# Stage one: a tile's statistics in front of a task's block maxima, and GpSimd's weight casts tied to the same place

**Profiler page.** One profiled execution on the slowest core, in us unless ns is written; L12 is line 12 of the kernel. 1 busy time (PEld: TensorE's weight loads), 2 busy tenths in 40 slices (PEclk: granted clock), 3 DMA queues, 4 the chain that ended last, 5 costly groups with the idle time before them and its releaser, 6 DMA issues.

```text
span 1965.3 us, 29502 instructions; the slowest of 8 cores (1957.7 to 1965.3 us)
## 1 busy us (share of the span) xinstructions
PE 1862.8 (95%) x9142; PEld 876.0 (45%) x9142; DVE 1654.7 (84%) x1907; ACT 785.5 (40%) x991; POOL 400.6 (20%) x356
## 2 busy tenths in 40 slices
PE   6899888889999999999999999999999999999998
PEld 3444334334444444444444444444444444444443
DVE  5799989868878779789716999999999999999986
ACT  4677676655343353454322222222223222223221
POOL 3245456454243242333300000000000000000000
PEclk9999999989999999999999999999999999999999
DMA  9898797776646547456799333333333433343332
GB/s 293 232 259 269 194 255 229 209 193 161 164 122 167 145 107 196 131 118 167 155 188 193 90 102 106 97 88 101 105 89 90 110 105 89 90 104 90 85 88 68
DMA packets 367273, 287.17 MB, mean 146 GB/s; under 512 B 299024, under 2 KB 308240, under 8 KB 366096
## 3 DMA queue, kind: packets, MB, share of 16 engines
q1 hardware_dynamic: 367120, 285.29, 56.1%
HBM read 153.63 MB, written 59.24 MB: 108 GB/s over the span
## 4 chain that ended last, share of the span: by engine, by line
PE 71%; DVE 9%; issue 9%; DMA 6%; ACT 2%; POOL 1%; SPq 1%; DVEq 0%; ACTq 0%; POOLq 0%
PE PS L1471 31%; PE PS L1486 15%; PE PS L1440 8%; PE PS L1451 7%; PE PS L1424 5%; DVE q_am L908 2%; DVE ob L938 2%; PE PS L1314 1%; DVE xf L924 1%; DMA wst<-c1T 1%; PE PS L1370 1%; DMA xa<-x 1%; DMA phi_h<-pq 1%; DVE xf L929 1%; PE PS L1382 1%
## 5 line engine op out<-in xcount | busy, mean ns | idle before, releaser
L1141 ACT ACTIVATE gam<-xf 128x1024 bf16<-128x1024 f32 (+1 forms) x196 | 198.2, 1011 | 531.3 <-DVE xf L924 530.8
L1471 PE MATMUL PS<-wg,xqT 128*128 128x512 bf16 (+1 forms) x1536 | 319.9, 361 | 2.0 <-DVE so L1040 2.0
L1471 PE MATMUL PS<-wu,xqT 128*128 128x512 bf16 (+1 forms) x1536 | 319.9, 361 | 0.0
L929 DVE SCALAR_TENSOR_TENSOR xf<-gam,xf 128x1024 f32<-128x1024 bf16 (+1 forms) x196 | 252.6, 1289 | 35.1 <-ACT gam L1141 34.3
L908 DVE TENSOR_REDUCE q_am<-xf 128x64 f32<-128x1024 f32 (+1 forms) x196 | 227.4, 1160 | 28.1 <-ACT xf L1145 7.2
L938 DVE SCALAR_TENSOR_TENSOR ob<-gam,q_sc 128x1024 bf16<-128x1024 bf16 (+1 forms) x196 | 243.7, 1243 | 2.2 <-DMA wqg_h<-ob 0.2
L924 DVE SCALAR_TENSOR_TENSOR xf<-xf,q_rc 128x1024 f32<-128x1024 f32 (+1 forms) x196 | 240.5, 1227 | 1.9
L1440 PE MATMUL PS<-xn2T,c1T_s 128*128 128x512 bf16 x1024 | 236.2, 386 | 0.1
L934 DVE SCALAR_TENSOR_TENSOR gam<-gam,xf 128x1024 bf16<-128x1024 bf16 (+1 forms) x196 | 229.8, 1172 | 2.4 <-DVE xf L929 0.5
L1486 PE MATMUL PS<-wdA,hqT 128*128 128x512 bf16 x1024 | 228.2, 381 | 0.6 <-DMA hqT<-ob 0.6
L1451 PE MATMUL PS<-c2T_s,hdd 128*128 128x512 bf16 x1024 | 222.5, 379 | 0.3 <-DVE so L1040 0.3
(11 more groups left out here) (93 smaller groups left out, 1861.9 us busy)
## 6 DMA issues: line engine op xcount, KB each, us to landing
xx<-x SPq DMA_DIRECT2D x32, 512.0 KB, 4.8
xf<-x SPq DMA_DIRECT2D x32, 512.0 KB, 4.5
xr<-x SPq DMA_DIRECT2D x32, 512.0 KB, 4.5
out<-xr SPq DMA_DIRECT2D x31, 512.0 KB, 4.1
xa<-x SPq DMA_DIRECT2D x30, 512.0 KB, 5.9
stg<-qkvT SPq DMA_DIRECT2D x24, 512.0 KB, 13.5
xf<-w_gate SPq DMA_DIRECT2D x22, 512.0 KB, 7.5
xf<-w_up SPq DMA_DIRECT2D x22, 512.0 KB, 6.0
```

Of the source, the lines that this page charges most:

```text
L929: v.scalar_tensor_tensor(y_, gam[k % 2][:, 0:w], FLOOR, y_, op.max, op.add).then_inc(S["q_sum"], 1)
L1141: a.activation(gam[k % 2][:, 0:w], xbuf(k)[:, 0:w], AF.Abs, scale=BIG).then_inc(S["q_abs"], 1)
L1471: done = pe.matmul(bank(b0 + j, GB[bi][1]), xqT[t % 3][:, ic, :], wts[bi][:, ic, :], start=(ic == 0), stop=(ic == 7))
```

**Old kernel.**

| what | value |
|---|---|
| median of 3 runs (lowest, highest) | 1970.57 us (1968.42, 2273.64) |
| profiled execution, slowest core | 1966.8 us |
| its span | 1965.3 us |
| TensorE busy / VectorE busy / ScalarE busy / GpSimd busy | 1862.8 / 1654.7 / 785.5 / 400.6 us |
| mean of one, whole span: sum (L929) / div (L924) / diff (L934) / out (L938) | 1289 / 1227 / 1172 / 1243 ns, 196 of each |
| mean of one max (L908) | 1160 ns, 196 of them |

**Reference program.**

```python
xn = _layernorm(x)                       # x: (16, 2048, 1024) f32
s  = attn(xn)                            # RMSNorm, q/k/v, linear attention with phi(t) = exp(-0.5*t*t),
                                         # proj, residual, RMSNorm, conv1 -> gelu -> conv2, residual
g  = silu(ffn(xn))                       # fp4_linear(silu(fp4_linear(x, w_gate)) * fp4_linear(x, w_up), w_down)
x  = x + s * g

def fp4_quant_dequant(x):                # blocks of 16 along the last dim
    xb = x.reshape(shape[:-1] + (shape[-1] // 16, 16))
    scale = jnp.maximum(jnp.max(jnp.abs(xb), axis=-1, keepdims=True) / 6.0, 1e-12)
    xn = xb / scale
    idx = jnp.searchsorted(_MID, jnp.abs(xn))
    return (_GRID[idx] * jnp.sign(xn) * scale).reshape(shape)
```

**Patch.** Where a task's max comes up in the list, at most one cast of GpSimd's and one tile's statistics are put in front of it (`beside`). It is done only if a tile's statistics are wanted or more than one cast is queued. A tile's statistics are wanted from two groups before their old place, and at the latest in front of that tile's own normalization. A GpSimd cast also waits until VectorE has done the quantization step that precedes that place in the list. The loads of the weights follow the casts not yet placed; ScalarE's casts stay where they were.

```diff
--- before.py
+++ after.py
@@ -74,6 +74,10 @@
 def wbefore_in_slot(n):
     had = [j for j in range(n) if wslot(j) == wslot(n)]
     return had[-1] if had else None
+
+
+
+STEP_DONE = {"max": "q_am", "scale": "q_sc", "rcp": "q_rc", "div": "q_y", "sum": "q_sum", "diff": "q_nq", "out": "q_out"}
 
 
 class Pace:
@@ -147,12 +151,42 @@
         self.units = []
         self.held = []
         self.pace = pace
+        self.wanted = []
+        self.casts = []
+        self.uncast = set()
+        self.done = set()
 
     def put(self, what, *of):
         self.units.append((what, *of))
 
     def quant(self, ns):
-        self.put("quant", self.pace.take(ns))
+
+
+        some = []
+        for step in self.pace.take(ns):
+            if step[0] == "max" and (self.wanted or len(self.casts) > 1):
+                self.put("quant", some)
+                some = []
+                self.beside()
+            some.append(step)
+        self.put("quant", some)
+
+    def beside(self):
+        if self.casts:
+            n = self.casts.pop(0)
+            self.put("w_cast", n)
+            self.uncast.discard(n)
+        if self.wanted:
+            t = self.wanted.pop(0)
+            self.put("stats", t)
+            self.done.add(t)
+
+    def cast(self, n):
+        if WJOBS[n][0] == "1":
+            self.put("w_cast", n)
+        else:
+            self.casts.append(n)
+            self.uncast.add(n)
 
     def group(self, what, *of):
 
@@ -163,6 +197,8 @@
             self.held.append(("phi_out", *of))
 
     def turn(self, t):
+        while t in self.wanted:
+            self.beside()
         self.put("norm1", t)
         self.held.append(("turn1", t))
 
@@ -183,9 +219,15 @@
                   (27, 2): (None, None, 31)})
     q_first = {(5, 1): [0], (5, 2): [1, 2], (5, 3): [3], (6, 0): [4], (6, 1): [5], (6, 2): [6, 7]}
     q_later = {(0, 1): 3, (0, 2): 4, (0, 3): 5, (1, 1): 6, (1, 3): 7}
+    want = {}
+    for (t, gi), (_, _, tile) in ahead.items():
+        if tile is not None:
+            want[(4 * t + gi - 2) // 4, (4 * t + gi - 2) % 4] = tile
     nl, nw = 4, 0
     for t in range(4, NT - 4):
         for gi in range(4):
+            if (t, gi) in want:
+                o.wanted.append(want[t, gi])
             o.group("kv"[gi // 2], t, gi % 2)
             o.quant(PA[0])
             if t < 8:
@@ -196,16 +238,14 @@
                 o.group("q", s, qc)
                 o.quant(PA[2])
             if gi == (2 if nl < NW4 else 1) and t > 4:
-                while nl < min(nw + (4 if nl < NW4 else 2), len(WJOBS)):
+                while nl < min(min([nw, *o.uncast]) + (4 if nl < NW4 else 2), len(WJOBS)):
                     o.put("w_in", nl)
                     nl += 1
-            turn, x, stats = ahead.get((t, gi), (None, None, None))
+            turn, x, _ = ahead.get((t, gi), (None, None, None))
             if turn is not None:
                 o.turn(turn)
             if x is not None:
                 o.held.append(("x_in", x))
-            if stats is not None:
-                o.put("stats", stats)
         if t == 17:
             o.put("zero", 1)
         if t > 4:
@@ -217,12 +257,18 @@
                 o.put("w_in", n)
         o.quant(PA[1])
         while t > 4 and nw < len(WJOBS) and nw < (t - 4) * 1.75:
-            o.put("w_cast", nw)
+            o.cast(nw)
             nw += 1
         if t % 4 == 3:
             for qc in range(3):
                 o.group("q", t // 4, qc)
                 o.quant(PA[2])
+    while nl < len(WJOBS) or o.casts:
+        if o.casts:
+            o.beside()
+        if nl < len(WJOBS):
+            o.put("w_in", nl)
+            nl += 1
     o.put("kv_mm", 27)
     for n, (s, qc) in enumerate([(6, c) for c in range(3, 8)] + [(7, c) for c in range(8)]):
         if n == 0:
@@ -599,6 +645,16 @@
 
         def blk(ap):
             return ap.rearrange("p (n b) -> p n b", b=16)
+
+
+        step_before, step = {}, None
+        for unit, *of in units:
+            if unit == "quant":
+                for what, k in of[0]:
+                    if what in STEP_DONE:
+                        step = S[STEP_DONE[what]], k + 1
+            elif unit == "w_cast":
+                step_before[of[0]] = step
 
 
 
@@ -856,6 +912,7 @@
                         p.wait_ge(*w_cast_done(NW4 - 2))
                     if which == "p" and ic == 0:
                         p.wait_ge(S["q_nq"], KX)
+                    p.wait_ge(*step_before[n])
                     p.tensor_tensor(projT[:, ic, :] if which == "p" else c2T[:, ic, :], wst[wslot(n)][:], gm[:], op.mult).then_inc(S["wp_cast"], 1)
                 elif unit == "bias":
                     p.wait_ge(S["gb_in"], 16)
```

**Effect.** New time over old: 1.0062, so slower.

The changed kernel is slower: the ratio to the kernel before is 1.0062, with a 95% interval of 1.0042 to 1.0082. The runs that the ratio uses are 1978.94, 1982.94 and, from a sixth run, 1979.2 us, against 1966.62 to 1970.57 us before; the median of the five timed runs, 2053.93 us, is higher because in some of them one die ran at a lowered clock, and the ratio leaves those out. In the profiled execution the slowest core's span is 1977.4 us against 1965.3 us.

The account below looks back on a forecast made before the run. The prediction took no engine as full in stage one, with VectorE, the fullest, setting the pace. Some 20 us less stretching minus 12 us more waiting left about 8 us net: 1963 us, with 1946 to 1979 holding it 8 times in 10.

Parts of the forecast that it names:

- VectorE's steps lose about 20 us of stretching: Stage one, 150 to 480 us: the two-input steps' excess over whole-span means is 29 us, some 20 of it from GpSimd's casts.
- Earlier statistics cost 0.5 us of wait for each of 24 tiles, 12 us: Stage one: statistics up to two groups earlier wait for the tile's load, 0.5 us more for each of 24 tiles, 12 us.
- "Nothing is removed otherwise", so 8 us net remain: Whole change: apart from the stretching and the added waits nothing is removed, leaving about 8 us net gain.
- Time taken from VectorE shortens the stage by part of it: Stage one: VectorE is fullest and ScalarE's evacuations, then TensorE, follow its pace, so part of its saved time shortens the stage.
- The strongest way to the other side: Most tiles' statistics stand 1.5 to 2 us before their load lands; 24 waits, about 40 us, outweigh 20 us: about 1985 us.

**Why the prediction was wrong.**

The prediction was 1963 us, 0.3% faster than before; the kernel came out 0.62% slower.

The main cause is one that it left out: the change delays casts, and the loads of the weights follow the casts not yet placed, so that some loads come to stand behind the very casts that need them. In tiles 22 to 25 ScalarE then waits 9.15 us and GpSimd 16.02 us for weights asked for too late, SyncE needs 10.47 us for three issues because the last of them waits for a cast, and VectorE waits 11.83 us for a tile whose load is stuck behind them. With only the places of the four loads concerned changed (three earlier, the one that held SyncE later), the ratio to the kernel before fell from 1.0062 to 0.9983 (0.9955 to 1.0011), and, with the statistics put back in their old places in both runs, from 1.0105 to 0.9984. In the kernel before ScalarE already waited 7.09 us at the first of these casts, and the same move was not tried there, so a part of that fall may not belong to the change; with that one load alone moved the ratio was 1.0058 (1.0024 to 1.0092), which shows no large gain from it.

- *VectorE's steps lose about 20 us of stretching.* Right: 22 us, 1459 to 1280 ns for each of the four steps with two inputs. The max stayed at 1209 and 1200 ns. The Trainium skill (SBUF — State Buffer, Who interferes with whom) has it that a VectorE instruction with two inputs in SBUF and a GpSimd instruction that reads SBUF contend, and that a tensor_reduce contends with none. The trace agrees: an out step took 3.38 us beside a cast and 1.22 us without, and the max did not move.
- *Earlier statistics cost 0.5 us of wait for each of 24 tiles, 12 us.* Right in mechanism, too small in sum. From 80 to 420 us VectorE's waits for tiles of x grew from 7.7 to 33.2 us on the profiled cores, by 25.5 us; 11.8 us of that is the one wait caused by the stuck loads. The other 13.7 us agree with the 12. But they are not the statistics' alone: moved with nothing else, these raised the waits only from 7.1 to 13.5 us (means of eight cores), while with VectorE's steps short as well and the four loads moved they were 27.1 us. So more than half of the added wait came only together with the moved casts and the shorter steps.
- *"Nothing is removed otherwise", so 8 us net remain (20 less 12).* This is the step that failed. The sum held only what the change does to VectorE and took the order of the other engines for unmoved. It had no term for the loads, though the diff bounds them by the casts not yet placed; the missing term was some 10 us, as the first gelu of the next stage shows (458.0 to 468.0 us, mean of the cores).
- *Time taken from VectorE shortens the stage by part of it.* Hardly, and the forecast then took the 8 us in full. With the four loads moved, the steps stayed short (1298 ns each, mean of eight cores, before 1448: some 19 us in all), yet the kernel was level with the one before, 0.9983; the waits for x, 27.1 us against 7.1 us, are 20 us more, as much as the steps gave. With the statistics in their old places as well there were few such waits (5.1 us), but the steps were long again (1425 ns) and the ratio was 0.9984. So each half lacks what the other gives, and no clear gain showed either way.
- *The strongest way to the other side* was named as waits of 1.5 to 2 us in most tiles, about 40 us against 20 us gained, giving about 1985 us (the sum gives about 1990). The side was right and the cause was not: besides the wait of 11.8 us there were 11 waits of 1.9 us on average, 21.4 us in all, too few to outweigh the gain. With the statistics put back alone, the kernel was at 1.0105 (1.0062 to 1.0147) though those waits were gone.

**What to carry to other kernels.**

When work in a shared order list is delayed, look at what is bounded by it: a load placed by "so many ahead of the work not yet done" moves with the work, and can land behind its own user. In the list, each load must stand well ahead of the instruction that needs it, and no issue on the queue's engine should need a cast that has just been listed, or all later loads stop behind it. In the waits view look at the longest single wait of each kind before the totals: three long waits in 40 us told more than a change of 22 us spread over a hundred steps. Then test which of them costs: the longest one, 16.02 us of GpSimd's, stayed at 17.7 us in a run where VectorE's longest wait for a tile had fallen to 5.3 us. And time saved on an engine that waits for loads can turn into more waiting: here 19 us of shorter steps went with 20 us of longer waits.

**What the runs showed of the hardware that was not expected.**

A cast on GpSimd and a two-input step on VectorE that overlap read as if each waited for the one that began first. With the statistics moved alone, a div step of the quantization ran from 201.81 us for 1.21 us; a cast begun 0.09 us after it took 3.34 us, and ended 2.22 us after the step. An out step begun at 202.94 us took 3.38 us, and ended 1.08 us after the cast. A cast that runs mostly beside the max and the statistics takes 2373 ns on average, and an out step by itself 1.22 us. So both long times are nearly the usual ones with a wait in front.

On one of the chips, pairs of neighbouring cores were granted 0.81 of the clock for a part of stage one while others were not. The windows view of the run with the four loads moved, cores 1 and 3:

```profile
130.00:230.00 100.00, 99.25 (x429) 43.65 (x428) 76.33 (x96) 70.36 (x102) 42.41 (x52) 0.82 0.93 234
```

```profile
130.00:230.00 100.00, 91.38 (x465) 42.78 (x464) 86.02 (x112) 75.65 (x111) 47.50 (x56) 0.97 0.91 254
```

0.82 lies between the two levels of 1.2 and 2.4 GHz. TensorE was busy 99.25 of 100 us at it and did 429 matmuls instead of 465; from 230 us on core 1 had 1.00 again. For the kernel before, cores under 0.98 of mean clock had spans of 1968.5 us on average on that chip, the others 1956.8 us. There 14 of the 16 runs that its ratios use had such cores; on the other chip, where the four loads were moved in two parts, it was 6 core spans of 184. What brings it on was not tried.
